# Queries and keys computed feature-major and spread by DMA into 32-row groups, in an adaLN transformer block followed by a learned rotation

## What was changed

Queries and keys come out of PE with features on the rows: 108 rows hold heads 0 to 2 of every group of four, in the order (r, d, j), and 72 more the fourth. The weight columns are put into that order once, by eight VectorE copies at the start. `qkv(b)` makes the 108-row parts of queries and keys; `qkv_rest(b)`, in the place of `keys_T` and `queries_T`, makes the 72-row part and the values, and signals that all are ready. ScalarE copies the parts to `flatQK` and `flatR`, and four DMAs on SyncE's queue spread them into the 32-row groups of `QK`. The maxima go into a tile of their own, one transpose turns them, ScalarE copies them, and one DMA puts them into row 9 of each group. `stacked`, the three copies of 512 columns on ScalarE and GpSimd's clearing of the column go. The softmax scale moves from the query copy into the exponential. A third modulated copy (`hT2[32:48]`) is made. In ScalarE's order `flattened(b+1)` and `values_copied(b+1)` stand ahead of `exponentials(b-1, 0)`, as `stacked(b+1)` did. Beside this, the order of `c` and `apart` in `eliminations` is changed; the DMAs that build A0 are spread over the first four turns and two queues, and the load of `gates` moves to ScalarE's queue.

```diff
-        qstk = [sb(f"qstk{p}", [128, H, SL]) for p in range(2)]
-        kstk = sb("kstk", [128, H, SL])
-        QT, QM = sb("QT", [128, 4, 128]), sb("QM", [128, 4, 128])
-        KT = [sb(f"KT{p}", [128, 4, 128]) for p in range(3)]
+        QK = [sb(f"QK{p}", [128, 4, 2, 128]) for p in range(3)]
+        mx = [sb(f"mx{p}", [128, 4, 4]) for p in range(2)]
+        maxT = [sb(f"maxT{p}", [H, 128]) for p in range(2)]
+        flatQK, flatR = sb("flatQK", [3 * 4 * D, 2, 128]), sb("flatR", [8 * D, 128])
...
+            def queries_and_keys(b):
+                sp.wait_ge(s_flat, 2 * b + 2)
+                wait(sp, s_ST, 2 * b - 4)
+                for r in range(3):
+                    sp.dma_start(QK[b % 3][32 * r:32 * r + D, :, :, :], flatQK[4 * D * r:4 * D * r + 4 * D, :, :]).then_inc(s_keys[b % 3], 16)
+                sp.dma_start(QK[b % 3][96:96 + D, :, :, :], flatR[:, :]).then_inc(s_keys[b % 3], 16)
+            def maxima(b):
+                sp.wait_ge(s_maxT, b + 1)
+                sp.dma_start(QK[b % 3][D:128:32, :, 0, :], maxT[b % 2][:, :]).then_inc(s_tops[b % 2], 16)
+            def entries(first, last):
+                for i in [i for i in range(RD - 1) if i % 4 < 3][first:last]:
+                    entry_row(sp, i)
+            queries_and_keys(0)
+            for b in range(B):
+                if b + 1 < B:
+                    queries_and_keys(b + 1)
+                if 1 <= b < 4:
+                    entries(13 * b - 3, 13 * b - 1)
+                maxima(b)
+                if b < 4:
+                    entries(13 * b - 1 if b else 0, 13 * b + 10)
...
-            act.dma_start(wqkv2[0:C2, :], W_qkv[C1:C, :]).then_inc(s_ldq, 16)
-            act.dma_start(wqkv2[C2:K2, :], b_qkv.rearrange("(a n) -> a n", a=1)).then_inc(s_ldq, 16)
+            for at in (0, 32):
+                act.dma_start(wqkv2[at:at + C2, :], W_qkv[C1:C, :]).then_inc(s_ldq, 16)
+                act.dma_start(wqkv2[at + C2:at + K2, :], b_qkv.rearrange("(a n) -> a n", a=1)).then_inc(s_ldq, 16)
...
-                for t, m, n in ((hT1[:, :], mod1, C1), (hT2[0:C2, :], mod2, C2)):
-                    nc.scalar.activation(t, bank[4][0:n, (0 if n == C1 else 128):(128 if n == C1 else 256)], ACT.Identity,
+                for t, m, n, at in ((hT1[:, :], mod1, C1, 256), (hT2[0:C2, :], mod2, C2, 384), (hT2[32:32 + C2, :], mod2, C2, 384)):
+                    nc.scalar.activation(t, bank[4][0:n, at:at + 128], ACT.Identity,
                                          bias=m[:, 0, b:b + 1], scale=m[:, 1, b:b + 1]).then_inc(s_hT, 1)
...
-            def keys_copied(b):
-                act.wait_ge(s_kT, b + 1)
-                wait(act, s_ST, 2 * b - 4)
-                nc.scalar.activation(KT[b % 3][:, :, :].rearrange("p j t -> p (j t)"), bank[5], ACT.Copy).then_inc(s_KT, 1)
-            def queries_copied(b):
-                act.wait_ge(s_qT, b + 1)
-                wait(act, s_S, 2 * b)
-                nc.scalar.activation(QT[:, :, :].rearrange("p j t -> p (j t)"), bank[4], ACT.Copy).then_inc(s_QT, 1)
-            def queries_again(b):
-                act.wait_ge(s_qmT, b + 1)
-                wait(act, s_ST, 2 * b)
-                nc.scalar.activation(QM[:, :, :].rearrange("p j t -> p (j t)"), bank[5], ACT.Copy).then_inc(s_QM, 1)
-            def stacked(b):
+            def flattened(b):
                 act.wait_ge(s_qkv, b + 1)
-                wait(act, s_qmT, b - 1)
-                wait(act, s_kT, b)
-                def per_head(which):
-                    return bank[4][:, C * which:C * which + C].rearrange("p (h d) -> p h d", h=H)
-                nc.scalar.activation(qstk[b % 2][:, :, 0:D], per_head(0), ACT.Copy, scale=SCALE).then_inc(s_stk, 1)
-                nc.scalar.activation(kstk[:, :, 0:D], per_head(1), ACT.Copy).then_inc(s_stk, 1)
+                wait(act, s_keys[(b - 1) % 3], keys_in(b - 1) if b else 0)
+                nc.scalar.activation(flatQK[:, :, :], banks[0:P3, 4:6, 0:128], ACT.Copy).then_inc(s_flat, 1)
+                nc.scalar.activation(flatR[:, :], bank[4][0:P1, 128:256], ACT.Copy).then_inc(s_flat, 1)
+            def values_copied(b):
                 wait(act, s_pv, 2 * b - 4)
-                nc.scalar.activation(V[b % 3][:, :, VO:VO + D], per_head(2), ACT.Copy).then_inc(s_V, 1)
+                nc.scalar.activation(V[b % 3][:, :, VO:VO + D], bank[5][:, 128:128 + C].rearrange("p (h d) -> p h d", h=H),
+                                     ACT.Copy).then_inc(s_V, 1)
+            def maxima_copied(b):
+                act.wait_ge(s_maxTp, b + 1)
+                wait(act, s_tops[b % 2], tops_in(b - 2) if b > 1 else 0)
+                nc.scalar.activation(maxT[b % 2][:, :], bank[4][0:H, 0:128], ACT.Copy).then_inc(s_maxT, 1)
             def exponentials(b, g):
                 act.wait_ge(s_ST, 2 * b + g + 1)
                 wait(act, s_pv, 2 * b - 1 + g)
-                nc.scalar.activation(E[:, g, :, :, :].rearrange("p r j t -> p r (j t)"), scored(g), ACT.Exp).then_inc(s_E, 1)
+                nc.scalar.activation(E[:, g, :, :, :].rearrange("p r j t -> p r (j t)"), scored, ACT.Exp,
+                                     scale=SCALE).then_inc(s_E, 1)
...
-                    stacked(b + 1)
+                    flattened(b + 1)
+                    values_copied(b + 1)
                 if weighing(b):
                     exponentials(b - 1, 0)
                 if only(b, B + 1):
                     modulated_main(0)
                     modulated_main(1)
-                if prepares(b):
-                    keys_copied(b + 1)
-                    queries_copied(b + 1)
...
+                if scoring(b):
+                    maxima_copied(b)
                 if weighing(b):
                     exponentials(b - 1, 1)
+                if isinstance(b, int) and 1 <= b < 4:
+                    for i in range(20 * b - 17, min(20 * b + 3, RD - 1), 4):
+                        entry_row(act, i)
...
-                link(TS(turned[:, :], pivots, 0.0, flip[:, :], ALU.is_ge, ALU.mult))
-                link(STT(apart[:, :], pivots, shift[:, :], turned[:, :], ALU.subtract, ALU.subtract))
+                got_turned = lk.mark(TS(turned[:, :], pivots, 0.0, flip[:, :], ALU.is_ge, ALU.mult))
                 wait(dve, s_noted, k)
                 dve.wait_ge(s_zm, k + 1)
+                got_c = lk.mark(STT(c[:, :], pivots, noted[:, :], zm[:, :], ALU.mult, ALU.add))
+                lk.need(got_turned)
+                link(STT(apart[:, :], pivots, shift[:, :], turned[:, :], ALU.subtract, ALU.subtract))
                 nc.vector.reciprocal(rec[:, :], apart[:, :]).then_inc(s_rec, 1)
-                got_c = lk.mark(STT(c[:, :], pivots, noted[:, :], zm[:, :], ALU.mult, ALU.add))
...
                 dve.wait_ge(s_S, 2 * b + g + 1)
-                wait(dve, s_qmT, b - 1)
-                nc.vector.tensor_reduce(qstk[b % 2][:, 8 * g:8 * g + 8, D:D + 1].rearrange("p (j r) a -> p r (j a)", r=4),
-                                        scored(g).rearrange("p r (j m) -> p r j m", j=2),
+                wait(dve, s_maxTp, b - 1)
+                nc.vector.tensor_reduce(mx[b % 2][:, :, 2 * g:2 * g + 2], scored.rearrange("p r (j m) -> p r j m", j=2),
...
+            def weights_by_group():
+                dve.wait_ge(s_ldq, 80)
+                for to, t in ((wp1, wqkv1), (wp2, wqkv2)):
+                    for which in range(2):
+                        heads = t[:, C * which:C * which + C].rearrange("p (j r d) -> p r d j", j=4, r=4)
+                        nc.vector.tensor_copy(to[:, P3 * which:P3 * which + P3].rearrange("p (r d j) -> p r d j", r=3, d=D),
+                                              heads[:, 0:3, :, :]).then_inc(s_wp, 1)
+                        nc.vector.tensor_copy(to[:, 2 * P3:2 * P3 + P1].rearrange("p (d j w) -> p d j w", d=D, j=4)[:, :, :, which],
+                                              heads[:, 3, :, :]).then_inc(s_wp, 1)
...
+            def flat_parts(b):
+                return [bank[4 + p][0:P3, 0:128] for p in range(2)] + [bank[4][0:P1, 128:256], bank[5][:, 128:128 + C]]
+            low, up = slice(0, K2), slice(32, 32 + K2)
             def qkv(b):
-                pe.wait_ge(s_hT, 2 * b + 2)
-                mm(bank[4][:, 0:3 * C], hT1[:, :], wqkv1[:, :], start=True, stop=False)
-                mm(bank[4][:, 0:3 * C], hT2[:, :], wqkv2[:, :], start=False, stop=True).then_inc(s_qkv, 1)
-            def stack_T(dst, stack, done):
-                for j in range(4):
-                    ins = pe.transpose(dst[:, 128 * j:128 * j + 128], stack[:, 4 * j:4 * j + 4, :].rearrange("p h s -> p (h s)"),
-                                       ident[:, :])
-                ins.then_inc(done, 1)
-            def keys_T(b):
-                pe.wait_ge(s_stk, 2 * b + 2)
-                wait(pe, s_QM, b - 1)
-                stack_T(bank[5], kstk, s_kT)
-            def queries_T(b):
-                pe.wait_ge(s_stk, 2 * b + 2)
-                pe.wait_ge(s_V, b + 1)
```

(100 more changed lines are left out.)

55 lines of the change are left out of this document (25 added, 30 removed).

## What the kernel has to compute

```python
# x (16,128,144); C=144, H=16 heads of D=9; cond (16,144)
ada = silu(cond) @ W_ada + b_ada            # shift, scale, gate for attention and for the MLP
h = layernorm(x) * (1 + scale_msa) + shift_msa
q, k, v = split(h @ W_qkv + b_qkv)          # 16 heads of 9
attn = softmax(q * D**-0.5 @ k.T)
x = x + gate_msa * ((attn @ v) @ W_proj + b_proj)
x = x + gate_mlp * (gelu(modulate(layernorm(x)) @ W_fc1 + b_fc1) @ W_fc2 + b_fc2)
# rotation of a 64-dimensional subspace
U, _ = qr(P)                                # P (144,64)
R = expm(A(cond))                           # A: skew 64x64 for each of the 16 batches
x = x + ((x @ U) @ R - x @ U) @ U.T
```

## The kernel as it stood

| what | value |
|---|---|
| time, median of 3 runs | 299.23 us (298.7 to 301.32) |
| profiled execution: own time / span | 301.93 us / 300.0 us |
| granted TensorE clock, mean | 0.976 |
| PE busy | 262.2 us (87%), 3219 matmuls |
| VectorE (DVE) busy | 199.3 us (66%) |
| ScalarE (ACT) busy | 130.1 us (43%) |
| GpSimd (POOL) busy | 121.2 us (40%) |
| DMA queues | 9605 packets, 8.41 MB |
| chain that ended last | PE 69%, DVE 17%, issue 9% |

### Profiler output for the unedited kernel

One profiled execution on the slowest core, in us unless ns is written; L12 is line 12 of the kernel. 1 busy time (PEld: TensorE's weight loads), 2 busy tenths in 40 slices (PEclk: granted clock), 3 DMA queues, 4 the chain that ended last, 5 costly groups with the idle time before them and its releaser, 6 DMA issues.

```text
span 300.0 us, 9036 instructions
## 1 busy us (share of the span) xinstructions
PE 262.2 (87%) x3219; PEld 180.2 (60%) x3219; DVE 199.3 (66%) x772; ACT 130.1 (43%) x274; POOL 121.2 (40%) x363
## 2 busy tenths in 40 slices
PE   1799699988998988989988799898877699999994
PEld 1547444655666666666665666767654435775983
DVE  7225976897778877799776876566756476741552
ACT  2104434645554544654634455564163246241221
POOL 7511454555543533674533454353242487300000
PEclk9999999999999979999999999999797899999999
DMA  7935200000000000000000000000000000000013
GB/s 204 259 73 199 121 4 10 11 10 7 6 2 2 2 3 0 4 2 3 2 2 0 3 5 0 2 4 2 4 0 2 1 3 0 2 0 0 3 39 120
DMA packets 9605, 8.41 MB, mean 28 GB/s; under 512 B 1888, under 2 KB 9158, under 8 KB 9432
## 3 DMA queue, kind: packets, MB, share of 16 engines
q1 hardware_dynamic: 9204, 7.07, 8.0%
q10 hardware_dynamic: 356, 0.75, 0.9%
HBM read 6.37 MB, written 1.20 MB: 25 GB/s over the span
## 4 chain that ended last, share of the span: by engine, by line
PE 69%; DVE 17%; issue 9%; POOL 2%; ACT 1%; ACTq 1%; DVEq 1%; POOLq 0%
PE banks L1336 6%; PE banks L1597 5%; PE banks L1367 5%; PE banks L1199 5%; PE banks L1379 5%; PE banks L1581 4%; PE banks L1440 4%; PE banks L1331 4%; PE banks L1395 4%; PE banks L1332 3%; PE banks L1416 2%; DVE qstk L970 2%; DVE apart L906 2%; PE banks L1405 2%; DVE coef L913 2%
## 5 line engine op out<-in xcount | busy, mean ns | idle before, releaser
L419 POOL TENSOR_TENSOR shift<-rec,mhalf 64x1 f32<-64x1 f32 x63 | 34.1, 542 | 98.9 <-DVE rec L909 98.6
L970 DVE TENSOR_REDUCE qstk<-banks 128x8 f32<-128x1024 f32 x32 | 39.1, 1222 | 5.4 <-PE banks L1367 4.9
L562 ACT ACTIVATE E<-banks 128x1024 f32<-128x1024 f32 x32 | 32.8, 1025 | 7.4 <-PE banks L1379 7.0
L905 DVE TENSOR_SCALAR turned<-banks,flip 128x1 f32<-128x1 f32 x64 | 13.6, 212 | 26.2 <-PE banks L1440 26.1
L1379 PEld LDWEIGHTS banks<-QM,KT 32*128 32x128 f32 x512 | 17.5, 187 | 15.4 <-issue 15.4
L1440 PE MATMUL banks<-Z,ident 64*64 64x65 f32 x256 | 21.1, 241 | 4.7 <-DVE Z L915 4.7
L1379 PE MATMUL banks<-QM,KT 32*128 32x128 f32 x512 | 23.6, 299 | 2.0 <-issue 2.0
L1367 PE MATMUL banks<-KT,QT 32*128 32x128 f32 x512 | 23.8, 300 | 1.2 <-DVE wskT L730 0.9
L1395 PE MATMUL banks<-E,V 128*32 128x128 f32 x512 | 21.4, 286 | 1.4 <-DVE tmp L921 0.7
L1440 PEld LDWEIGHTS banks<-Z,ident 64*64 64x64 f32 x256 | 13.0, 133 | 15.7 <-issue 9.6
L1367 PEld LDWEIGHTS banks<-KT,QT 32*128 32x128 f32 x512 | 17.7, 189 | 7.5 <-issue 7.5
(11 more groups left out here) (251 smaller groups left out, 564.0 us busy)
## 6 DMA issues: line engine op xcount, KB each, us to landing
gates<-gates_dram SPq DMA_DIRECT2D x1, 2304.0 KB, 8.6
x_all<-in_x_dram SPq DMA_DIRECT2D x4, 288.0 KB, 6.1
out_dram<-x_all SPq DMA_DIRECT2D x8, 144.0 KB, 2.0
wskew<-in_L_cond_W_dram SPq DMA_DIRECT2D x4, 283.5 KB
A<-v SPq DMA_DIRECT2D x63, 4.0 KB
wada<-in_L_cond_W_ada_dram ACTq DMA_DIRECT2D x1, 432.0 KB
wfc1a<-in_L_cond_W_fc_dram SPq DMA_DIRECT2D x1, 288.0 KB
wfc2a<-in_L_cond_W_fc_dram SPq DMA_DIRECT2D x1, 288.0 KB
```

Of the source, the lines that this page charges most:

```text
L419: link(nc.gpsimd.tensor_tensor(shift[upper64, :], rec[lower, :], mhalf[lower, 0:1], ALU.pow))
L562: nc.scalar.activation(E[:, g, :, :, :].rearrange("p r j t -> p r (j t)"), scored(g), ACT.Exp).then_inc(s_E, 1)
L970: nc.vector.tensor_reduce(qstk[b % 2][:, 8 * g:8 * g + 8, D:D + 1].rearrange("p (j r) a -> p r (j a)", r=4), scored(g).rearrange("p r (j m ...
```

## Expected

PE's work would save 1.3 us a turn, 18 us over 14 turns, but a wait for ScalarE's exponential would take that gain and lose 3 to 5 us net: 303 us, range 292 to 311.

## Timing with the edit

Change in run time: +32.7%.

The changed kernel takes 400.82 us (median of 10 runs) against 300.8 us for the kernel before: a ratio of 1.327, 95% interval 1.3195 to 1.3345. The changed kernel is slower by a third.

A forecast was written before the change was run, and what follows sets the result against it.

The forecast's parts named there:

- a turn is 1.3 us shorter by PE's work: PE's work in each turn: transposes and third stack go, maxima's transpose comes; 1.3 us saved, 18 us over 14 turns.
- leaned to slower (chance 0.46): Sign for the whole kernel: slower by over 1% 0.46, within 1% 0.24, faster by over 1% 0.30.
- the wait that it reckoned with: Before the scores, PE waits for ScalarE's exponential, behind qkv's second half and three copies; expected to lose PE's gain.
- the scores would start 1.2 us later: First half of a turn: scores start near 178.5 instead of 177.32, 1.2 us later, behind three copies and the exponential.
- the forecast had 0.5: Net loss per turn in about half of the 14 turns: 0.5 us.
- 0.3 and 0.35: Second half of the turn gives back 0.3 us of transposes and some 0.35 us of the delay.
- 0.3 more for the second bank: In squaring turns the maxima's transpose also waits for a second bank to be read, 0.3 us.
- let the wait vanish in about half of the turns: Of 14 turns, about half lose 0.5 us; the others, where VectorE's matrix work hid the delay, lose nothing.
- 3 to 5 us in all: Net loss over the 14 turns, from about half of them losing 0.5 us: 3 to 5 us.
- the lost transposes: Eight transposes of keys and queries take 1.0 us of PE's order, the third stack about 0.45 us; both go.
- the keys a turn and the maxima about 4 us: Time the DMAs have for keys and maxima; enough if they land in 2 to 3 us.

## Afterwards

### Why the prediction was wrong

**What went wrong.** The forecast was 303 us with a range to 311; the kernel takes 400.8. Every duration in its sum was read at a granted clock near 1, and the sum had no term for the clock. The step that failed is that tacit one, under its line that a turn is 1.3 us shorter by PE's work: that the new matmuls would run at the speed of the old ones, with the clock put at nothing without a reason. The changed kernel's granted clock is 0.668 on the mean against 0.976, at 0.50 for most of the attention loop, so PE's busy time rose from 262.2 to 338.3 us with hardly more instructions. The forecast leaned to slower (chance 0.46), and slower came; but the wait that it reckoned with is worth about a quarter of the 100 us, so the sign is in good part luck.

**The main cause.** Scores and transposed scores, 1024 matmuls in the trace, used to contract over 32 rows of each row group, most of them zeros (thick scores below), and now contract over 9 and 10 (thin scores). At the same clock that saves no time, 270 ns at the least in both. But it takes the clock away: with nothing but this in the kernel before, all transposes and waits left as they were, the granted clock fell to 0.849 and the time rose by 11% (1.104 to 1.119), to 332.3 us. PE was busy for all of the stretch from 70 to 100 us in that run and was still granted 1.2 GHz, so it is not idleness that keeps the clock low. The fall came at 63 us, behind two gaps of 0.44 and 0.66 us; the kernel before has them at the same place, 0.45 and 0.65 us, and stays at full clock. What about the filled rows the chip reacts to, no run shows. In the changed kernel, with the exponential moved ahead so that PE does not wait for it, going back to 32 rows takes the time from 374.3 to 310.2 us and the clock from 0.684 to 0.905.

**The second cause, and how they multiply.** The forecast said that the exponential would come behind the second half of qkv and three copies, and that the scores would start 1.2 us later for it. This was right in place and, in a squaring turn, near in size. In the changed kernel with 32 rows put back, such a turn at full clock has its scores 1.33 us later than before (6.78 us from the scores ahead of them against 5.45), with PE idle 1.81 us in front of them. The second half of the turn gives 0.20 us back, and the turn takes 13.59 us against 12.46: 1.13 us more, where the forecast had 0.5. Part of that is a slip in its sum: 1.2 us less 0.3 and 0.35, and 0.3 more for the second bank, make 0.85. What it had wrong is how often: it let the wait vanish in about half of the turns and came to 3 to 5 us in all, net of what the transposes give back. In the trace the wait stands in 17 places, 26.8 us in all. Putting the exponential first gave 26.5 us with thin scores and 51.5 us with thick ones; thick scores gave 39.2 us with the wait and 64.1 without:

| scores | wait as changed | exponential first |
|---|---|---|
| 9 and 10 rows | 400.8 us, clock 0.668 | 374.3 us, clock 0.684 |
| 32 rows | 361.7 us, clock 0.81 | 310.2 us, clock 0.905 |

The 361.7 and the 374.3 us are single runs, and the changed kernel's ten runs spread over 9 us, so the differences hold to some us. With thin scores the gap costs itself and no clock (0.684 without it, 0.668 to 0.690 in the changed kernel's runs). With thick ones it costs clock as well (0.81 to 0.905). Each cure is worth 25 us more when the other is there. The Trainium skill, "TensorE: Matmul & The Clock Gate", section "What's actually happening", puts the clock down to how busy PE has been of late; by that rule a gap costs clock, and the pair 0.81 and 0.905 agrees. A reader who takes "busy" as the busy share of the page misses the larger part here: the kernel before with thin scores was 90% busy, more than the 87% of the kernel before as it was, at a lower clock.

**The transposes.** The forecast counted the lost transposes as pure gain, 1.3 us of PE a turn. With 32 rows and the exponential first, at full clock, a turn is in fact 0.8 us shorter than before (11.06 against 11.86 us in turns 5 to 9); that is the change as a whole, as no run took the transposes away alone. But twelve idle 128x128 transposes a turn, put into the kernel with thin scores and the exponential first, left the time at 374.3 us and raised the mean clock from 0.684 to 0.766, in one run. Up to turn 8 they raised no clock and cost time, turn 10 beginning 22.4 us later; in turns 10 to 14 the clock was 0.99 instead of 0.58, and the 22.4 us came back. So they may also have been holding the clock up, which is not shown for the whole loop. With 32-row scores they are hardly needed, as that kernel, with 128-row matmuls for the last features as well, reached 0.938 without any transpose of stacks.

**The DMAs.** The forecast gave the keys a turn and the maxima about 4 us and held both for free. No wait of PE for the DMA of the maxima stands in the traces of the changed kernel and of those with 32 rows. In the kernel with 32 rows and the exponential first, PE's weight loads waited 3.7 us for the keys in six places, and its matmuls 2.0 us in three. A cost that the forecast left out is ScalarE's queue: five issues of A0 rows in each of three turns held the modulated copy up by 2.5 us each time, 7.4 us in all. Moving them to SyncE's queue, with 128-row matmuls for the last features in both kernels, gave nothing (310.9 us against 310.2), since VectorE then waited 6.9 us for the last rows.

**What stays open.** With both cures the kernel still takes 3.7% more than before (3.1 to 4.3%). Its first five turns are 13.9 us longer, the ten after them 6.1 us shorter. The clock is 0.73 in those first five. With the 17-row matmuls made 128 rows high these turns have clock 0.97 and are 8.3 us shorter, so most of the 13.9 us goes with the clock and about 5.6 us are left at nearly full clock, where PE is busy for 48.2 of 60.4 us against 50.4 of 54.8 before: waits. But the total stayed at 310.2 us, as turns 10 to 14 and the end then ran at a lower clock; why, is open. Open is also why thin scores cost 33 us in the kernel before and 64 in the changed one without the wait: with thin scores it still takes 374.3 us, 42 more than the kernel before with thin scores, and neither the idle transposes (374.3) nor 128-row matmuls for the last features (372.1) brought that back.

### What to carry to other kernels

Cutting zero rows off a matmul's contraction saved no TensorE time here and cost granted clock: 33 us on top of 299, with no other edit. When a change makes TensorE's work thinner or takes padding, transposes or other "waste" away, put a term for the clock into the sum, and read the granted clock of the first run before anything else. Where PE is the busiest engine, look also at what an in-order neighbour has queued ahead of the instruction that frees PE's output banks: one exponential moved ahead of three copies on ScalarE was worth 51.5 us once the scores contracted over 32 rows again.

### What was not expected of the hardware

- The granted clock stayed at half for 30 us on end with PE busy at 10.00 of 10.00 us, in a kernel whose only difference was 9 and 10 rows instead of 32 in four row groups; the rows taken away added nothing but zeros. It had fallen behind gaps of 0.44 and 0.66 us, which the kernel before has as well, at full clock.
- More work can be free: 176 additional 128x128 transposes of the identity left 374.3 us at 374.3 us, since the mean clock rose by 0.08 (one run).
- A DMA issue is not short on the queue that issues it. Three issues of queries and keys held SyncE's queue for 2.37 us and the fourth for 0.77:

```profile
181.32 2.37 SPq L354 DMA_DIRECT2D QK<-flatQK  x3
...
183.74 0.77 SPq L355 DMA_DIRECT2D QK<-flatR  x1
```

  and in turn 1 of the changed kernel five issues for A0 held ScalarE's for 3.44 us, with PE idle 2.14 us behind the copy that came next:

```profile
63.17 3.44 ACTq L302 DMA_DIRECT2D A<-v  x5
...
66.72 1.27 ACT L552 ACTIVATE hT<-banks,mod 128x128 f32<-128x128 f32 x3 [2.53 <-issue]
...
68.04 0.76 PE L1385 MATMUL banks<-hT,wp 128*108 128x128 f32 x2 [2.14 <-ACT hT L552]
```
